# Last layer of a four-layer model: the shared expert split around the gathered tiles, row sends in the softmax stage, token transposes between projections

## The diff under test

The shared expert loses its own stage. Its scratch moves to another buffer, its code becomes a class with one method for each engine and chunk, and the stage of the gathered tiles calls it: two chunks ahead of the tiles, two behind them. The choice of the first three tiles' experts moves ahead of the first chunks. The 16 row sends move to GpSimd in the softmax stage, where they wait for the last routing step. In the first stage the four token transposes and their copies move between the first eight projections.

```diff
-    def tensor_front(self, pe):
+    def tensor_front(self, pe, turn=True):
...
-        for n in range(TURNS):
...
+        if turn:
+            for n in range(TURNS):
+                self.turn_tokens(pe, n)
...
-def shared_expert(core, area, y):
...
-        @block.gpsimd
-        def _(pool):
-            pool.wait_ge(core.loaded["slots3"], 16)
-            for n in range(BLK):
-                send_row(pool, core, 3, n).then_inc(rows_in_slots, 16)
-            pool.wait_ge(rows_in_slots, 16 * BLK)
...
+class SharedExpert:
...
+    def tensor(self, pe, c):
+        core, ps, hid = self.core, self.core.ps, self.hid
+        for h in range(HB3):
+            if c >= 1:
+                pe.wait_ge(self.hid_ready, (c - 1) * HB3 + h + 1)
+            for bank, w, ready in ((self.act_bank, self.act_w, self.act_ready), (self.up_bank, self.up, self.up_ready)):
+                pe.matmul(ps[:, bank + h, :], lhsT=w[:, h, :], rhs=core.xn[:, c * TW:(c + 1) * TW], start=True, stop=True).then_inc(ready, 1)
+        if c >= 2:
+            pe.wait_ge(self.y_ready, c - 1)
+        for h in range(HB3):
+            pe.wait_ge(self.hid_ready, c * HB3 + h + 1)
+            for b in range(TB):
+                mm = pe.matmul(ps[:, self.out_bank + c % 2, b * P:(b + 1) * P], lhsT=hid[:, h, b * P:(b + 1) * P], rhs=self.post[:, h, :],
+                               start=(h == 0 and b == 0), stop=(h == HB3 - 1), skip_group_check=True)
+        mm.then_inc(self.out_ready, 1)
...
-        kept = area.at
-        shared_expert(core, area, y_shared)
-        area.at = kept
+        shared = SharedExpert(core, Area(core, core.big_a), y_shared)
...
+    FIRST = 2
...
+            if layer == 3:
+                pe.wait_ge(core.loaded["f3"], 16)
+                for c in range(FIRST):
+                    shared.tensor(pe, c)
+                pe.wait_ge(shared.hid_ready, FIRST * HB3)
+                pe.wait_ge(shared.y_ready, FIRST)
             run(pe, (2, turn), (1, inputs), (0, output))
+            if layer == 3:
+                pe.wait_ge(xt_ready, NT)
+                pe.wait_ge(hid_ready, NT)
+                for c in range(FIRST, TURNS):
+                    shared.tensor(pe, c)
+                pe.wait_ge(shared.hid_ready, TURNS * HB3)
+                pe.wait_ge(shared.y_ready, TURNS)
...
             dve.sem_inc(y_ready, 2)
+            if layer == 3:
+                for m in range(3):
+                    choose(0, m)
+                for c in range(FIRST):
+                    shared.vector(dve, c)
             run(dve, (3, choose), (1, hidden), (0, scale))
+            if layer == 3:
+                for c in range(FIRST, TURNS):
+                    shared.vector(dve, c)
...
-            r.tensor_front(pe)
+            r.tensor_front(pe, turn=False)
...
+                    if n % 2 == 1 and n < 2 * TURNS:
+                        r.turn_tokens(pe, n // 2)
             r.tensor_count(pe, r.taken, 1)
...
+                if n % 2 == 0 and 2 <= n <= 2 * TURNS:
+                    r.store_tokens(act, [n // 2 - 1])
...
+    rows_in_slots = core.sem("bna_rows_in_slots")
...
+        @block.gpsimd
+        def _(pool):
+            pool.wait_ge(core.loaded["slots3"], 16)
+            pool.wait_ge(r.step, r.total)
+            pool.wait_ge(r.tokens_ready, TURNS)
+            for n in range(BLK):
+                send_row(pool, core, 3, n).then_inc(rows_in_slots, 16)
+            pool.wait_ge(rows_in_slots, 16 * BLK)
```

More of the change, by code:

```diff
@@ L909, in __init__ @@
             self.passed, self.expert_of = take(self.NT, self.EXPERTS), take(self.NT)
-    def tensor_front(self, pe):
-        core, ps, tokens = self.core, self.ps, self.banks["tokens"]
+    def tensor_front(self, pe, turn=True):
+        core, ps = self.core, self.ps
         pe.wait_ge(core.loaded[f"w{self.layer}"], 16)
@@ L917, in tensor_front, with turn_tokens @@
         mm.then_inc(self.logits_ready, 1)
-        for n in range(TURNS):
[L919 to L924, removed]
+        if turn:
+            for n in range(TURNS):
+                self.turn_tokens(pe, n)
+    def turn_tokens(self, pe, n):
+        core, ps, tokens = self.core, self.ps, self.banks["tokens"]
+        if n >= len(tokens):
+            pe.wait_ge(self.tokens_ready, n - len(tokens) + 1)
+        for b in range(TB):
+            mm = pe.transpose(ps[:, tokens[n % len(tokens)], b * P:(b + 1) * P], core.xn[:, (n * TB + b) * P:(n * TB + b + 1) * P],
+                              core.c("ident"))
+        mm.then_inc(self.tokens_turned, 1)
     def tensor_count(self, pe, mask, signals):
@@ L935, in scalar_front, with store_tokens @@
         self.store_tokens(act)
-    def store_tokens(self, act):
+    def store_tokens(self, act, some=range(TURNS)):
         tokens = self.banks["tokens"]
-        for n in range(TURNS):
+        for n in some:
             act.wait_ge(self.tokens_turned, n + 1)
@@ new lines, with __init__, scalar, vector @@
+class SharedExpert:
+    def __init__(self, core, area, y):
+        self.core, self.y = core, y
+        weights = core.big_b[:, 0:3 * H3].rearrange("p (a h m) -> p a h m", a=3, h=HB3)
+        self.act_w, self.up, self.post = weights[:, 1], weights[:, 0], weights[:, 2]
+        self.sil, self.hid = area.take(HB3, TW), area.take(HB3, TW)
+        self.act_bank, self.up_bank, self.out_bank = 0, 2, 4
+        self.act_ready, self.up_ready, self.sil_ready, self.hid_ready, self.out_ready, self.y_ready = (
+            core.sem(f"shared_{n}") for n in ("act", "up", "sil", "hid", "out", "y"))
+    def tensor(self, pe, c):
[9 more added lines that the diff above has]
+            pe.wait_ge(self.hid_ready, c * HB3 + h + 1)
+            for b in range(TB):
+                mm = pe.matmul(ps[:, self.out_bank + c % 2, b * P:(b + 1) * P], lhsT=hid[:, h, b * P:(b + 1) * P], rhs=self.post[:, h, :],
+                               start=(h == 0 and b == 0), stop=(h == HB3 - 1), skip_group_check=True)
+        mm.then_inc(self.out_ready, 1)
+    def scalar(self, act, c):
+        for h in range(HB3):
+            n = c * HB3 + h
+            act.wait_ge(self.act_ready, n + 1)
+            if n >= HB3:
+                act.wait_ge(self.hid_ready, n - HB3 + 1)
+            act.activation(self.sil[:, h, :], self.core.ps[:, self.act_bank + h, :], ACT.Silu).then_inc(self.sil_ready, 1)
+    def vector(self, dve, c):
+        core, ps = self.core, self.core.ps
+        for h in range(HB3):
+            n = c * HB3 + h
+            dve.wait_ge(self.up_ready, n + 1)
+            dve.wait_ge(self.sil_ready, n + 1)
+            if c >= 1:
+                dve.wait_ge(self.out_ready, c)
+            dve.tensor_tensor(self.hid[:, h, :], self.sil[:, h, :], ps[:, self.up_bank + h, :], ALU.mult).then_inc(self.hid_ready, 1)
+        dve.wait_ge(self.out_ready, c + 1)
+        dve.tensor_tensor(self.y[:, c * TB:(c + 1) * TB, :], ps[:, self.out_bank + c % 2, :].rearrange("p (b d) -> p b d", d=D),
+                          core.shared_gate[:, c * TB:(c + 1) * TB].unsqueeze(2).broadcast_to([P, TB, D]), ALU.mult).then_inc(self.y_ready, 1)
@@ L1581, in hidden @@
                     act.activation(sil[:, m % 2, :], ps[:, IN_BANK + 2 * (m % 2) + 1, :], ACT.Silu).then_inc(sil_ready, 1)
+            if layer == 3:
+                load_functions(core, act, SILU_AND_TANH)
+                for c in range(FIRST):
+                    shared.scalar(act, c)
             run(act, (2, store_x), (1, hidden))
+            if layer == 3:
+                for c in range(FIRST, TURNS):
+                    shared.scalar(act, c)
             if layer == 1:
@@ L1606, in scale @@
                 dve.tensor_tensor(to, out, rows[:, m % LONG, :, D + 1:D + 2].broadcast_to([P, SUB, D]), ALU.mult).then_inc(y_ready, 1)
+            chosen = []
             def choose(i, m):
+                if layer == 3 and type(i) is int and i == 0 and m < 3 and m in chosen:
+                    return
+                chosen.append(m)
                 dve.tensor_copy(at_expert[:, m % RING:m % RING + 1], core.weights_of[:, bass.ds(i * LONG + m, 1)]).then_inc(expert_ready, 1)
             dve.sem_inc(y_ready, 2)
+            if layer == 3:
+                for m in range(3):
+                    choose(0, m)
+                for c in range(FIRST):
+                    shared.vector(dve, c)
             run(dve, (3, choose), (1, hidden), (0, scale))
+            if layer == 3:
+                for c in range(FIRST, TURNS):
+                    shared.vector(dve, c)
             def join(i):
@@ L1618, in join @@
                 other = y_shared if layer == 3 else back[:, 1]
+                if layer == 3:
+                    dve.wait_ge(shared.y_ready, i + 1)
                 dve.tensor_tensor(back[:, 0, at, :], back[:, 0, at, :], other[:, at, :], ALU.add).then_inc(joined, 1)
@@ L2969, in _ @@
         def _(act):
-            r.scalar_front(act)
+            act.wait_ge(r.shifted, 1)
+            act.activation(r.prob, r.logit, ACT.Exp).then_inc(r.exped, 1)
```

(4 more changed lines are left out.)

## The program it belongs to

```python
# attention of layer 3
xa = x @ (W_attn + A @ B).T                       # three projections: q, k, v
xa = (xa - mean) * rsqrt(var + eps) * gamma + beta  # over all tokens
att = softmax(causal(q @ k.T / sqrt(128)))
s = ((att @ v) @ W_proj.T) @ Wm_proj.T
# feed-forward of layer 3: 7 routed experts, one per token, and 1 shared expert
routed, shared = softmax(x @ Wg[:, :7]), softmax(x @ Wg[:, 7:])
y = 0
for w1, w2, gate in experts:
    a, b = split(x @ w1)
    y += gate[:, None] * ((silu(b) * a) @ w2)
```

## Baseline

| | us |
|---|---|
| median of 3 runs (lowest, highest) | 1478.05 (1477.74, 1486.7) |
| profiled execution's own time | 1483.56 |
| its span | 1481.9 |
| TensorE busy in the span | 1150.0 (78%) |
| VectorE busy | 884.0 (60%) |
| ScalarE busy | 590.1 (40%) |
| GpSimd busy | 645.7 (44%) |
| mean granted TensorE clock | 0.88 of full speed |

### Its profile

The page is one execution under the profiler, slowest core; times in us unless marked ns, Lnnn a source line. Parts: engine busy times, 40 slices in busy tenths (PEclk is TensorE's granted clock), DMA queues, the critical chain, the costliest instruction groups (busy, mean ns, idle before and its releaser), DMA issues. The chain is left out here.

```text
span 1481.9 us, 21784 instructions
## 1 busy us (share of the span) xinstructions
PE 1150.0 (78%) x8376; PEld 756.6 (51%) x8376; DVE 884.0 (60%) x1548; ACT 590.1 (40%) x1164; POOL 645.7 (44%) x591
## 2 busy tenths in 40 slices
PE   5126778996878698687999998688888768977784
PEld 3014556885655488543555555233344337745473
DVE  2775872332576412167778786459999949546223
ACT  3004113232567444341455555455666540135221
POOL 0017533332206356524555554227877737200463
PEclk8558899998879899888999999789999879967897
DMA  4911003002001256403000000001122119200243
GB/s 164 375 44 52 1 1 81 22 24 75 0 2 43 85 167 193 148 15 143 2 3 2 2 2 2 1 15 75 82 85 86 57 73 358 91 6 1 90 137 109
DMA packets 49577, 107.94 MB, mean 73 GB/s; under 512 B 6147, under 2 KB 35715, under 8 KB 44326
## 3 DMA queue, kind: packets, MB, share of 16 engines
q1 hardware_dynamic: 38838, 74.65, 14.0%
q0 software_dynamic: 10640, 31.93, 6.5%
HBM read 75.92 MB, written 40.32 MB: 78 GB/s over the span
## 5 line engine op out<-in xcount | busy, mean ns | idle before, releaser
L502 POOL DMA_INDIRECT slots<-work,slot_of x80 | 80.2, 1002 | 228.2 <-SPq L1390 99.9
L2289 DVE TENSOR_REDUCE work<-banks 128x3 f32<-128x384 f32 x256 | 124.7, 551 | 52.9 <-PE banks L2178 52.9
L2246 ACT ACTIVATE work<-banks 128x384 f32<-128x384 f32 x256 | 104.9, 496 | 97.8 <-PE banks L2201 97.8
L2334 POOL TENSOR_SCALAR_AFFINE_SELECT work<-work 128x512 f32<-128x512 f32 x128 | 78.5, 637 | 62.8 <-ACT work L2246 62.8
L1544 PE MATMUL banks<-work 128*128 128x256 f32 x296 | 77.1, 407 | 26.0 <-DMA work<-in_l_rows,work 25.6
L1640 POOL DMA_INDIRECT choice_out<-work x74 | 72.3, 977 | 49.7 <-DVE work L1606 32.2
L1339 DVE TENSOR_TENSOR work<-work,banks 128x384 f32<-128x384 f32 x64 | 31.2, 488 | 89.1 <-PE banks L1274 76.9
L2773 POOL TENSOR_TENSOR work<-work 128x2048 f32<-128x2048 f32 x16 | 72.6, 4535 | 25.3 <-DVE work L2739 25.3
L1544 PEld LDWEIGHTS banks<-work 128*128 128x128 f32 x296 | 56.8, 202 | 37.5 <-issue 21.3
L2614 PE MATMUL banks<-big_a,xn 128*128 128x512 f32 x128 | 74.8, 667 | 0.0
L1352 POOL DMA_INDIRECT choice_out<-work x40 | 38.4, 959 | 77.4 <-DVE work L1331 67.6
(11 more groups left out here) (476 smaller groups left out, 2978.7 us busy)
## 6 DMA issues: line engine op xcount, KB each, us to landing
combine<-big_b SPq DMA_DIRECT2D x16, 1024.0 KB, 3.8
big_a<-combine SPq DMA_DIRECT2D x12, 1024.0 KB, 6.9
work<-choice_out SPq DMA_DIRECT2D x20, 256.0 KB, 4.3
work<-slots SPq DMA_DIRECT2D x37, 130.0 KB, 3.6
big_a<-in_expert_w SPq DMA_DIRECT2D x1, 4096.0 KB, 14.1
big_b<-combine SPq DMA_DIRECT2D x4, 1024.0 KB, 6.6
slots<-in_empty SPq DMA_DIRECT2D x1, 2990.0 KB, 29.3
slots<-in_empty SPq DMA_DIRECT2D x1, 2600.0 KB, 10.6
```

Of the source, the lines that this page charges most:

```text
L502: return pool.indirect_dma_start(core.dram[f"slots{layer}"], bass.IndirectOffsetOnAxis(ap=core.slot_of[:, n:n + 1], axis=0), core.rows_sen ...
L2246: act.activation(pt[:, w % P_RING, g, :], ps[:, banks_of["turned", n], 0:W3], ACT.Exp).then_inc(exp_ready, 1)
L2289: dve.tensor_reduce(m[:, j, g, :], ps[:, banks_of["score", n], 0:W3].rearrange("p (a k) -> p a k", a=3), AX.X, ALU.max, negate=True).then_ ...
L2334: ins = pool.affine_select(a, a, [[0, GROUPS], [1, P]], ALU.is_ge, 0.0, base=0, channel_multiplier=-1)
```

## Forecast, written ahead of the run

It took a string of stages, each closed by a barrier, to bound the kernel. Terms: 18.2 - 1.5 + 0.7 = 17.4, less 0.9 for overrun; 1478 - 16.5 = 1461.5 us, 1456 to 1468 in 8 of 10 cases.

## Timing with the edit

The kernel now needs 1.4% less time.

The changed kernel takes 1460.32 us (median of 4 runs, 1457.8 to 1463.68) against 1480.62 for the kernel before, timed beside it (1477.74 to 1486.7). The ratio is 0.9855, with a 95% interval of 0.9832 to 0.9878: by the ratio 21.5 us less, between 18 and 25; the medians lie 20.3 apart. Executions of one kernel spread by several us, so the ratios and their intervals carry the sizes, and a trace shows where in one execution the time went. The profiled execution took 1460.56 us, its span is 1458.8.

What follows compares the result with a forecast made beforehand.

Steps and rivals of the forecast that it cites:

- the main mechanism: Last layer: stages closed by barriers; with sends and two shared chunks moved, the first tile's product ends 18.2 us earlier.
- The sends fit in the softmax stage: Softmax stage: 16 sends at 1.28 us take 20.4 us from 1348.0 and just fit before it ends near 1372.2.
- The 0.9 us put down for an overrun: Softmax stage: 0.9 us taken off the summed gain of 17.4 us for sends that overrun the softmax.
- The rival named beside the forecast: Softmax stage: VectorE slows sends to about 2.4 us each, stage ends 18 us later, kernel takes 1479; no separate chance given.
- The first tile starts once two shared chunks are done: Tile stage: chunks end at 1385.9, tile 0 needs about 3.8 us more: 1389.7 in place of 1407.95, gaining 18.2 us.
- The two chunks behind the tiles cost 1.5 us: Ending: two chunks take 11.8 us, results return in 10.2 us, so the ending starts about 1.5 us later.
- Turning tokens between the projections gives 1 us at most: First stage: same TensorE work, one wait of 0.38 us removed, count still behind all projections; 0.7 us in the sum.
- 52.7: Tile stage: us from the first tile's product to the last send, about 50 of them GpSimd's 39 issues at 1.28 us.

## Afterwards

### Why the prediction was right

The forecast was a gain of 16.5 us, to 1461.5, within 1456 to 1468; the kernel takes 1460.32, and the gain against runs of before beside it is 21.5 us by the ratio (18 to 25), 20.3 by the medians. The direction and the main mechanism were right, the gain was put too low. That the time came within 1.2 us is in part luck: the forecast started from 1478, and the runs of before beside the changed kernel had a median of 1480.62, which made up for some of the gain that it missed.

**The main cause.** Before, a stage of its own held two things side by side that were equally long: the shared expert (24.4 us on TensorE and VectorE with the barrier) and the 16 row sends on GpSimd (19.2 us from first to last start, 23 until GpSimd left the stage). The tiles could start only behind both, and then waited again for the first weights. The change takes both out of that place: from the start of the shared expert to the first tile's product 15.5 us pass in place of 35.5. It takes both parts. With the sends alone moved to the softmax stage the kernel kept 0.9987 of its time (0.9966 to 1.0007), since the shared expert still held the stage. With the shared expert split and the sends left in the tile stage it took 1474.4 us, 14.1 more than the changed kernel, TensorE standing idle for 14.6 us until the rows had been sent and loaded. With both, and the token transposes put back as they were, it kept 0.9868 (0.984 to 0.9896), which is most of the 0.9855 of the whole change. The earlier choice of the first three tiles' experts, which lets their weights be fetched before the chunks, goes with the split in all these kernels; no run separates it.

**The sends fit in the softmax stage: right.** They were taken at 1.28 us each, their spacing in the shared expert's stage, and that is the spacing in the softmax stage too (1345.84 to 1365.03 us, 15 steps), while VectorE was busy 14.8 of those 20.2 us. The 0.9 us put down for an overrun did not come: the last send starts 3.5 us before VectorE's last copy of the stage does, a send lands 2.3 us after its issue (median), and the stage's end does not wait for GpSimd. The forecast's own rows had left no reason for it: 20.4 us of sends from 1348.0 end at 1368.4, 3.8 before the stage's end at 1372.2. The rival named beside the forecast, VectorE holding the sends back to 2.4 us each, did not occur; it was also priced too high, as 38.4 us from 1348.0 end 14 us behind the stage and not 18. The Trainium skill, in "DMA: Bandwidth & Descriptors", section "SWDGE vs HWDGE vs iDMA", has such a mechanism: GpSimd writes the descriptors of its transfers into SBUF, and VectorE locks it out of that while it works in a 2-port mode. This trace shows no sign of that with the operations of this stage.

**The first tile starts once two shared chunks are done: right, mis-sized by 1.7 us.** The forecast was 17.2 us from the start of the stage to the first product, with the duration of before for the first chunk's input products, 5.37 us. In the changed kernel they take 3.67 us, as the granted clock is 1.00 there and was 0.69 in the stretch before (1372.4 to 1377.9); 15.5 us in all. In the kernel with the transposes put back they take 5.37 again, and the stretch is 17.2 us, the forecast's number.

**The two chunks behind the tiles cost 1.5 us: right in kind, it was 2.2.** From the last scaling to the first join 10.9 us pass in place of 8.7. The forecast set 11.8 us of chunks against 10.2 of return, counted from 1457.2, but only the first half of the last tile's products ends there. The second half ends at 1458.3, which leaves 9.2 us to the first join; in the changed kernel it is 11.4. With all four chunks ahead of the tiles the kernel takes 1469.0 us, 8.6 more: 10.8 us of work cost 2.2 where the core would have waited for results on their way back through memory.

**Turning tokens between the projections gives 1 us at most: wrong.** This is the step that failed. The forecast counted the same TensorE work in another order, less one wait of 0.38 us. Alone, the new order makes the kernel 5.2 us faster (ratio 0.9965, 0.9942 to 0.9988). The trace shows why: the work is the same, but its rate isn't. Before, TensorE runs at half clock (1.2 GHz) for the first 20.1 us of the stage, counted from the first router product, through the router's products, all transposes and seven projection products; with the transposes between the projections the half clock ends 13.4 us into the stage. So three more projection products and all transposes run at 2.4 GHz, and the last routing step starts 41.6 us into the stage in place of 46.1. The row of the transposes that the forecast used showed it: 1.97 us for eight of them, where eight take 1.04 us at full clock, in the kernel that has them last. The forecast priced a moved operation at the rate of the place it came from.

**The tiles between first and last: not in the sum.** They took 48.9 us in place of 50.8. With the same tile code it was 49.2 with the sends put back, 49.6 with all chunks ahead, 49.7 with the transposes put back, 49.1 with only the sends moved and 50.4 with only the transposes moved. So this stretch varies by up to 1.9 us from one profile to another, the 1.9 us here are not shown to come from the change, and the trace's 24.6 us may overstate the gain by as much; the timed 21.5 is the better number.

**Added up by the traces.** The forecast's 16.5 us miss 1.7 at the first chunk, 0.9 for the overrun and 3.8 at the turning (4.5 to the start of the shared expert, where 0.7 was put), and have 0.7 too much at the ending: 22.2. The tiles' 1.9 and 0.4 in the last additions, neither in the forecast, bring it to 24.5 of the trace's 24.6. One number of the forecast that is in no sum was misread: from the first tile's product (1407.95) to the last send's start (1462.24) 54.3 us pass, not 52.7.

### What to carry to other kernels

Where a stage is held by two equally long strands on different engines, moving one of them gained nothing here; cost the stage as the maximum, move both, and test each alone so that a null result isn't read as a useless part. Independent work is cheap in a place where the core waits for a round trip through memory (10.8 us of it cost 2.2 here), and the indirect sends went under a stage in which GpSimd was idle, at no loss of pace. When TensorE work is moved, read the granted clock at the old place and at the new one and price it at the new one's rate, and also what follows behind it.

### What the runs showed of the hardware

**The moment at which TensorE's clock rose went with the order of the work.** With the transposes ahead of the projections the rate doubled 5.9 us after the first projection, in three kernels of three (first projection 14.2 us behind the first router product); with the transposes between or behind them it doubled 3.3 to 3.6 us after it, in five of five (first projection at 10.0 us). In both cases TensorE had been busy for all but a few waits of up to 1.1 us, at half clock. The Trainium skill, in "TensorE: Matmul & The Clock Gate", Part 1, says that the array is throttled by default and that activity releases it. The traces agree in that the clock stood at half behind the idle 3.6 us at the stage's start and rose during work; 18.6 busy us passed first in the kernel before, and 12.3 in the one with only the transposes moved. The page also says that the number of slow products differs between runs of one kernel. No kernel here has two profiles to show that, so chance is not ruled out; across the eight kernels, one profile each, the two groups did not mix.

**The difference reached 50 us further.** In the softmax stage of before the granted clock is 0.50 from 30.0 to 46.8 us behind the first router product. In the changed kernel it is 0.51 from 26.6 to 37.0 and 0.56 from 40.0 to 43.9. The input products of the first shared chunk, behind an idle time of 1.05 us in every kernel and with the granted clock at 1.00 in the 6 us ahead of it, took 5.37 us in the three kernels with the transposes ahead and 3.67 in the five others. What carries this over is not shown; no run here isolates it.

**Sixteen indirect sends kept their pace of 1.28 us** in the softmax stage, with VectorE busy 14.8 of 20.2 us, as in the shared expert's stage, where it was busy much less (7.0 us of the 20 from 1380).
